# A spectral image operator's pixel part, worked in pairs of PSUM banks with the roots taken on packed rows

### What is the reference?

```python
h = layer_norm(x @ fc0_w + fc0_b, ln0_g, ln0_b)      # over 32 channels
for i in range(4):
    x1 = spectral_conv(h, w1, w2)                    # rfft2, 12 x 12 modes twice, mixed, irfft2
    x2 = einsum('bchw,oc->bohw', h, conv_w[i]) + conv_b[i]
    h = layer_norm(x1 + x2, ln_g[i], ln_b[i])        # over the channels of a pixel
    if i < 3:
        h = gelu(h)
h = gelu(h @ fc1_w + fc1_b)
h = gelu(h @ fc2_w + fc2_b)
return (h @ fc3_w + fc3_b)[..., 0]
```

### What was edited?

The pixel part works in eight pairs of chunks. The inverse w transform has its table for two image rows on 64 rows of the array (12 modes padded to 16), so two such matmuls, on the upper and the lower half of the array, write two banks; the convolution is two matmuls of 512 columns on every second pair of image rows. ScalarE evicts the pair with its bias to Z and squares it from there. Four matmuls of 32 output rows each put the means of four groups of 256 pixels into four column groups of one bank, ScalarE takes the root on 128 x 256, VectorE corrects it there in three small operations, and four matmuls of 64 rows spread it over two banks. VectorE then multiplies Z by it. The corrected root is minus twice the root, which the factor -0.5 in the gain takes up. Finish (GELU or the identity, with gain and shift) and the transposes go by pairs, and the w transform waits for all eight.

```diff
-    iw = np.zeros((HBLK, MODES, 2, HBLK, SIDE))
+    iw = np.zeros((2, 2, 16, 2, 2, SIDE))
     weight = np.where(ky == 0, 1.0, 2.0)[:, None] / PIX
-    for h in range(HBLK):
-        iw[h, :, 0, h] = weight * np.cos(aw).T
-        iw[h, :, 1, h] = -weight * np.sin(aw).T
+    for h in range(2):
+        iw[:, h, :MODES, 0, h] = weight * np.cos(aw).T
+        iw[:, h, :MODES, 1, h] = -weight * np.sin(aw).T
+    gather = np.zeros((TILE_IMG, CH, TILE_IMG, 8))
+    spread = np.zeros((2, 2, 2, TILE_IMG, 8, TILE_IMG, CH))
+    for b in range(TILE_IMG):
+        gather[b, :, b] = 1.0 / CH
+        for half in range(2):
+            spread[half, :, half, b, 0, b] = 1.0
...
-            dve.tensor_scalar(q("gain"), q("gain"), -1.0, None, ALU.mult).then_inc(negated, 1)
+            dve.tensor_scalar(q("gain"), q("gain"), -0.5, None, ALU.mult).then_inc(negated, 1)
...
-        YB, VB = 5, 3
-        LAG = 2
+        NP = 8
+        PAIR = 2 * CHUNK
+        PER_T = PIX // PAIR
+        CASE = CHUNK // 2
+
+
+        FINISH_AT = {6: range(0, 4), NP + 1: range(4, NP)}
+        TURN_AT = {7: range(0, 3), 8: range(3, 4), NP + 2: range(4, NP)}
...
-        T = sb("T", [P, TILES, SIDE, MODES, 2])
+        T = sb("T", [P, TILES, SIDE, 16, 2])
         TT = sb("TT", [P, TILES, N_HBLK, P])
-        SQ = sb("SQ", [P, YB, CHUNK])
-        RS = sb("RS", [P, YB, CHUNK])
+        SQ = sb("SQ", [P, 4, CHUNK])
+        RS = sb("RS", [P, 4, CHUNK])
...
+        def part(A, p):
+
+            g, q = p // PER_T, p % PER_T
+            return A[:, g, PAIR * q:PAIR * q + PAIR]
+
+        def rows_by_two(A, p):
+
+            return part(A, p).rearrange("p (k e n) -> p e k n", e=2, n=2 * SIDE)
+
+        roots = RS[:, :, :].rearrange("p (o a) (b n) -> p o (a b) n", o=2, b=2)
...
-            def norm(n, make):
-
-                for c in range(NCH + LAG):
-                    if c < NCH:
-                        if c >= YB:
-                            pe.wait_ge(scaled, n * NCH + c - YB + 1)
-                        make(c).then_inc(y_done, 1)
-                    if c >= LAG:
-                        v = c - LAG
-                        if v >= VB:
-                            pe.wait_ge(corrected, n * NCH + v - VB + 1)
-                        pe.wait_ge(sq_done, n * NCH + v + 1)
-                        pe.matmul(PS[:, YB + v % VB, :], t("mean"), SQ[:, v % YB, :], start=True, stop=True).then_inc(var_done, 1)
+            def norm(n, make, case_free=None):
+
+                for s in range(NP + 2):
+                    if s < NP:
+                        if s >= 2:
+                            pe.wait_ge(y_kept, n * NP + s - 1)
+                        make(s).then_inc(y_made, 1)
+                    if 1 <= s <= NP:
+                        p = s - 1
+                        if p < 2 and case_free is not None:
+                            case_free(4 + p)
+                        if p >= 2:
+                            pe.wait_ge(rooted, n * NP + p - 1)
+                        pe.wait_ge(squared, n * NP + p + 1)
+                        for j in range(4):
+                            frm = SQ[:, 2 * (p % 2) + j // 2, CASE * (j % 2):CASE * (j % 2) + CASE]
+                            mm = pe.matmul(PS[32 * j:32 * j + 32, 4 + p % 2, 0:CASE], t("gather"), frm, start=True, stop=True)
+                        mm.then_inc(var_made, 1)
+                    if s >= 2:
+                        p = s - 2
+                        if p == 0 and case_free is not None:
+                            case_free(6)
+                            case_free(7)
+                        if p >= 1:
+                            pe.wait_ge(norm_done, n * NP + p)
+                        pe.wait_ge(rooted, n * NP + p + 1)
+                        for half in range(2):
+                            for e in range(2):
+                                rows = slice(64 * e, 64 * e + 64)
+                                mm = pe.matmul(PS[:, 6 + e, CASE * half:CASE * half + CASE], t(f"spread{half}")[rows, :], roots[rows, p % 2, 3, :], start=True, stop=True)
+                        mm.then_inc(spread_made, 1)
 
             def first(octet):
-                def make(c):
-                    pe.wait_ge(pix_split, octet * NCH + c + 1)
-                    return pe.matmul(PS[:, c % YB, :], fc0c[:, :], pixels(PIXELS, c), start=True, stop=True)
+                def make(p):
+                    pe.wait_ge(pix_split, octet * NCH + 2 * p + 2)
+                    for e in range(2):
+                        mm = pe.matmul(PS[:, 2 * (p % 2) + e, :], fc0c[:, :], rows_by_two(PIXELS, p)[:, e, :, :], start=True, stop=True)
+                    return mm
                 return make
...
-                pe.wait_ge(turned, it * HALVES + TILES)
-                pe.wait_ge(scaled, n * NCH)
-                pe.wait_ge(corrected, n * NCH)
+                pe.wait_ge(turned, (it + 1) * NP)
                 pe.sem_inc(passed, 1)
                 for group in range(GROUPS):
-                    along_w(group, 0)
-                pe.wait_ge(turned, (it + 1) * HALVES)
-                pe.sem_inc(passed, 1)
-                for group in range(GROUPS):
-                    along_w(group, 1)
+                    for v in range(2):
+                        along_w(group, v)
...
-                def both(c):
-
-                    if c < YB:
-                        bank_kept(c)
-                    if LAG <= c < LAG + VB:
-                        bank_kept(YB + c - LAG)
-                    v, g, j = c // (TILES * JN), c // JN % TILES, c % JN
-                    table = t("iw")[0:HBLK * KRI, :].rearrange("p (h w) -> p h w", w=SIDE)[:, :, WIDE * v:WIDE * v + WIDE]
+                def both(p):
+
+                    if p < 2:
+                        bank_kept(2 * p)
+                        bank_kept(2 * p + 1)
+                    g, q = p // PER_T, p % PER_T
+                    for e in range(2):
+                        pe.matmul(PS[:, 2 * (p % 2) + e, :], conv[:, :], rows_by_two(Z, p)[:, e, :, :], start=True, stop=False)
                     for k in range(4):
-                        block = PS[:, c % YB, P * k:P * k + P]
-                        pe.matmul(block, conv[:, :], pixels(ZT, c)[:, HBLK * k:HBLK * k + HBLK, :], start=True, stop=False)
-                        mm = pe.matmul(block, TT[0:HBLK * KRI, g, 4 * j + k, :], table, start=False, stop=True)
+                        for e in range(2):
+                            rows = slice(64 * e, 64 * e + 64)
+                            mm = pe.matmul(PS[:, 2 * (p % 2) + e, P * k:P * k + P], TT[rows, g, 4 * q + k, :], t("iw")[rows, :], start=False, stop=(k == 3))
                     return mm
 
-                norm(n, both)
+                norm(n, both, bank_kept)
...
-                def finish(k):
-                    act.wait_ge(norm_done, n * NCH + JN * (k + 1))
-                    act.activation(half_of(ZT, k), half_of(ZT, k), func, bias=vecs[:, 2:3], scale=vecs[:, 1:2]).then_inc(z_done, 1)
-
                 act.wait_ge(vecs_ready, n + 1)
-                for c in range(NCH + LAG):
-                    if c < NCH:
-                        act.wait_ge(y_done, n * NCH + c + 1)
-                        if c >= YB:
-                            act.wait_ge(norm_done, n * NCH + c - YB + 1)
-                        act.activation(SQ[:, c % YB, :], PS[:, c % YB, :], ACT.Square, bias=vecs[:, 0:1]).then_inc(sq_done, 1)
-                    if c >= LAG:
-                        v = c - LAG
-                        act.wait_ge(var_done, n * NCH + v + 1)
-                        act.activation(RS[:, v % YB, :], PS[:, YB + v % VB, :], ACT.Abs_reciprocal_sqrt, bias=epsb[:, 0:1]).then_inc(root_done, 1)
-                        act.wait_ge(root_done, n * NCH + v + 1)
-                        act.activation(SQ[:, v % YB, :], RS[:, v % YB, :], ACT.Square, bias=epsb[:, 1:2], scale=0.5 ** 0.5).then_inc(half_square_done, 1)
-                    for k in range(HALVES):
-                        if FINISH_AT[k] == c and func is not None:
-                            finish(k)
+                for s in range(NP + 2):
+                    if s < NP:
+                        act.wait_ge(y_made, n * NP + s + 1)
+                        two = PS[:, 2 * (s % 2):2 * (s % 2) + 2, :].rearrange("p e (k n) -> p e k n", n=P)
+                        act.activation(rows_by_two(Z, s), two, ACT.Identity, bias=vecs[:, 0:1]).then_inc(y_kept, 1)
+                        act.wait_ge(y_kept, n * NP + s + 1)
+                        act.activation(SQ[:, 2 * (s % 2):2 * (s % 2) + 2, :].rearrange("p a n -> p (a n)"), part(Z, s), ACT.Square, bias=epsb[:, 1:2]).then_inc(squared, 1)
+                    if 1 <= s <= NP:
+                        p = s - 1
+                        act.wait_ge(var_made, n * NP + p + 1)
+                        if p >= 2:
+                            act.wait_ge(rooted, n * NP + p - 1)
```

(84 more changed lines are left out.)

### What does the profiler show before the change?

The page is one execution under the profiler, slowest core; times in us unless marked ns, Lnnn a source line. Parts: engine busy times, 40 slices in busy tenths (PEclk is TensorE's granted clock), DMA queues, the critical chain, the costliest instruction groups (busy, mean ns, idle before and its releaser), DMA issues. The chain is left out here.

```text
span 7316.5 us, 158908 instructions
## 1 busy us (share of the span) xinstructions
PE 5840.0 (80%) x64322; PEld 3879.1 (53%) x64322; DVE 3925.4 (54%) x5799; ACT 3820.7 (52%) x6527; POOL 252.3 (3%) x36
## 2 busy tenths in 40 slices
PE   4887887887887878879878939999996657994775
PEld 3664754745746646737736713333332446993553
DVE  6666566566556665665565560000003675554888
ACT  3555556455555565575465536666665224442342
POOL 0000000000000000000000000000000000000000
PEclk9888888888888888888888879999998676775887
DMA  2101101101111101101101110000000000000000
GB/s 87 47 31 54 54 24 54 54 25 54 54 40 64 51 28 54 51 28 54 51 28 53 51 31 2 2 2 2 2 2 1 0 0 3 5 5 14 0 0 13
DMA packets 31643, 214.11 MB, mean 29 GB/s; under 512 B 20144, under 2 KB 24624, under 8 KB 25520
## 3 DMA queue, kind: packets, MB, share of 16 engines
q1 hardware_dynamic: 30960, 204.36, 7.2%
HBM read 198.68 MB, written 6.93 MB: 28 GB/s over the span
## 5 line engine op out<-in xcount | busy, mean ns | idle before, releaser
L1071 ACT ACTIVATE E<-att_ps 128x512 f32<-128x512 f32 x1278 | 750.3, 593 | 356.9 <-PE att_ps L1022 356.7
L357 PE MATMUL PS<-SQ,tab 128*128 128x512 f32 x1280 | 748.6, 675 | 183.9 <-ACT SQ L516 96.0
L455 PE MATMUL PS<-tab,TT 96*128 96x128 f32 x4096 | 791.2, 274 | 0.0
L454 PE MATMUL PS<-Z,conv_now 128*128 128x128 f32 x4096 | 790.0, 274 | 0.0
L454 PEld LDWEIGHTS PS<-Z,conv_now 128*128 128x128 f32 x4096 | 650.5, 190 | 200.2 <-issue 192.5
L1034 PE MATMUL att_ps<-E,X 64*64 64x512 f32 x5112 | 727.6, 607 | 27.2 <-ACT E L1071 17.6
L579 DVE SCALAR_TENSOR_TENSOR Z<-PS,vecs_now,RS 128x512 f32<-128x512 f32 x640 | 478.8, 748 | 501.4 <-ACT RS L520 500.1
L1022 PE MATMUL att_ps<-queries,XP 64*64 64x512 f32 x5112 | 727.2, 597 | 23.9 <-issue 13.6
L455 PEld LDWEIGHTS PS<-tab,TT 96*128 96x128 f32 x4096 | 619.9, 191 | 0.0
L516 ACT ACTIVATE SQ<-PS,vecs_now 128x512 f32<-128x512 f32 x640 | 434.2, 681 | 253.5 <-PE PS L455 204.9
L1086 DVE COPY sums_feature<-att_ps 128x512 f32<-128x512 f32 x18 | 12.5, 692 | 935.6 <-PE att_ps L1034 935.6
(11 more groups left out here) (256 smaller groups left out, 10408.6 us busy)
## 6 DMA issues: line engine op xcount, KB each, us to landing
WS<-in_spec SPq DMA_DIRECT2D x32, 4608.0 KB, 14.8
ZW<-in_pix SPq DMA_DIRECT2D x9, 4096.0 KB, 13.4
HML<-in_weights SPq DMA_DIRECT2D x1, 2760.0 KB, 9.5
result<-H SPq DMA_DIRECT2D x1, 2240.0 KB, 12.0
hid<-in_txt SPq DMA_DIRECT2D x4, 308.0 KB, 3.9
att<-mha_of SPq DMA_DIRECT2D x64, 17.8 KB
att<-mha_of SPq DMA_DIRECT2D x64, 17.5 KB
hid<-TT SPq DMA_DIRECT2D x64, 16.0 KB
```

What stands on the lines that cost most here:

```text
L357: pe.matmul(PS[:, YB + v % VB, :], t("mean"), SQ[:, v % YB, :], start=True, stop=True).then_inc(var_done, 1)
L454: pe.matmul(block, conv[:, :], pixels(ZT, c)[:, HBLK * k:HBLK * k + HBLK, :], start=True, stop=False)
L455: mm = pe.matmul(block, TT[0:HBLK * KRI, g, 4 * j + k, :], table, start=False, stop=True)
L1071: act.activation(E[:, j % 4, :], ps[:, j % 4, :], ACT.Exp, accum_out=SUM[:, j, bass.ds(n, 1)]).then_inc(weighed, 1)
```

### How fast was the old version?

| | |
|---|---|
| time, median of 3 runs (lowest to highest) | 7321.06 us (7317.29 to 7336.42) |
| profiled execution, its own time | 7318.27 us |
| its span | 7316.5 us |
| mean granted TensorE clock | 0.849 |
| TensorE matmuls busy | 5840.0 us (80%) |
| VectorE busy | 3925.4 us (54%) |
| ScalarE busy | 3820.7 us (52%) |
| GpSimd busy | 252.3 us (3%) |

### What happened to the run time?

New time over old: 1.0097, so slower.

The changed kernel takes 7393.68 us (median of 4 runs, 7390.45 to 7403.12); the kernel before, in the runs beside it, 7321.21 us. The ratio is 1.0097, with a 95% interval of 1.008 to 1.0115: it became slower by about 72 us, where 132 us less were forecast.

The account below looks back on a forecast made before the run. TensorE was taken to bound the Fourier layers' pixel part, ScalarE and VectorE the first norm. Gains of 56 (first norms), 52 (last layers) and 24 us (GELU layers) sum to 132: 7,190 us, range 7,060 to 7,320.

Parts of the forecast that it names:

- The first norm: In each octet's first norm, ScalarE needs 2.7 us a pair instead of 4.2; gain 7 us, 56 in eight octets.
- Side by side on the array: TensorE in the pixel part: row halves and column groups overlap, so a pair takes about 4.15 us with loads, not 5.28.
- The GELU layers: Pixel part to transposes: turns end at 754 instead of 758.6; less the exposed transform, 1 us each, 24 in all.
- the walk: Stepping through a GELU layer's order: four finishes, two table loads delay the last pair; turns 0 to 2 its roots.
- The bare w transform: Behind the last transposes: the first halves' w transform no longer runs under the tail; minus 4 us.
- The last layer: Last layer of each octet: 9 us of matmuls saved, 2.5 lost filling the deeper pipeline: 6.5, in all 52.
- The strongest rival: GELU layers: finishes and turns before the last pair's deep chain cost 8 us more each, giving 7,380 us; slower 0.11.

### Why was the prediction wrong?

**The outcome.** The kernel became 72 us slower (7394 us instead of 7321) because what it saved on TensorE in a GELU layer was lost at the end of the same stage, and the w transform, which before began under the transposes, now stands bare and on a cold TensorE behind them. The pixel part's matmuls take 34.3 us a layer instead of 39.9, but the time from the last of them to the last transpose grew from 17.5 to 23.1 us, and the stage takes 57.47 us instead of 57.45. From the last transpose to the mode mixing a GELU layer then takes 20.76 us instead of 18.74. With the same stretch behind the first norm that is 55 us in all, the largest of the terms that are left; the first norm itself adds 29 us, and the last layer, which has neither GELU nor transposes, gives back 21. With the early start of the w transform put back (the left image halves first, under the transposes of the right ones) the kernel took 7356 us instead of 7394, so this alone is about half of the loss. With all finishes and transposes moved to the end it took 7334 us, and its operator part, the span up to the last fc1 matmul, was as long as that of the kernel before (4284 and 4281 us in the profiled runs).

The forecast was 132 us less: 56 from the first norms, 24 from the GELU layers and 52 from the last layers, the bare w transform charged at 4 us a layer. It was off by 204 us. The first norm makes 117 of them and the end of the GELU stage 111; the last layer makes 31, the w transform was charged 73 too much, and the rest is rounding and other stretches.

**Side by side on the array: right, but 0.5 us too cheap.** A pair was forecast at 4.15 us and takes 4.63. The halves and column groups do overlap: the sixteen records of the inverse transform, 1,024 columns in all, end within 1.09 us, where 1,024 columns of the convolution take 1.91. Gather, spread, convolution and inverse transform cost 0.57, 1.06, 1.91 and 1.09 us where 0.44, 0.87, 1.74 and 0.88 had been set, at a full granted clock (1.00 from 724 to 746 us). Of these 0.7 us the forecast had charged 0.22 as loads. They lie where one part follows another: the first steps of a part are about 0.1 us longer than those in its middle. The Trainium skill, "TensorEngine Tiling (Array Packing)", section Tiling Modes, says that a change of the tiling mode drains TensorE. A pair has four such changes, and the trace is in line with it in that the lost time lies at them; no run here separates the drain from the weight loads.

**The first norm: one of the two steps that failed.** The forecast took eight pairs at 2.7 us, ScalarE working without a pause, and let the transposes end 42 us behind ScalarE's start. In the octet that it had walked they end 55.5 us behind it, against 52.4 before. ScalarE is not the bound there: it waits for the matmul of a new pair, 0.7 to 2.4 us and once, behind the stall told below, 8.76. VectorE and TensorE wait for each other in turn (VectorE's and then TensorE's timeline; L598 is the multiply, L601 the first step of a root, L383 the spread):

```profile
642.05 1.22 DVE L598 TENSOR_TENSOR Z<-Z,PS 128x1024 f32<-128x1024 f32 x1 [1.32 <-PE PS L383]
643.19 0.42 DVE L601 SCALAR_TENSOR_TENSOR RS<-PS,RS 128x256 f32<-128x256 f32 x1
...
645.84 1.22 DVE L598 TENSOR_TENSOR Z<-Z,PS 128x1024 f32<-128x1024 f32 x1 [1.32 <-PE PS L383]
```

```profile
644.67 1.14 PE L383 MATMUL PS<-RS,tab 64*128 64x256 f32 x8 [1.55 <-DVE RS L605]
```

VectorE corrects a pair's root only behind the multiply of the pair before, TensorE's next spread waits for that root, the next multiply waits for that spread, and a new pair's matmul stands in TensorE's program behind it. A pair takes 3.79 us so, at a full clock (1.00 from 640 to 650 us), and 4.73 us where the spread runs at the half clock (2.08 us instead of 1.14). The kernel before did a chunk in 1.90 us here (VectorE's timeline, its first operation on two chunks):

```profile
618.34 0.74 DVE L579 SCALAR_TENSOR_TENSOR Z<-PS,vecs_now,RS 128x512 f32<-128x512 f32 x1
...
620.24 0.74 DVE L579 SCALAR_TENSOR_TENSOR Z<-PS,vecs_now,RS 128x512 f32<-128x512 f32 x1
```

That is 3.8 us a pair, so the pace of this stage did not fall at all. In seven of the eight octets a GpSimd instruction also stops VectorE for 5.8 to 7.1 us in the middle, as it did in the kernel before for 7.0 to 7.7. The forecast walked the new order from nothing and left this stall out, while the time that it compared with contained it. By estimate from these rows the pace (seven steps, 1.1 us more each) and the stall (7.1 us) make up the 14 us that were missing. With eight octets the stage was forecast 88 us shorter and became 29 us longer. No run changed its pace: with the early transposes moved forward it took 61.95 us and with finishes and transposes last 62.52, instead of 61.88, so neither order shortens it.

**The GELU layers: the other step that failed, the tail too short in the walk.** The transposes were forecast to end 53 us after the first matmul, and end after 57.5. About three of the missing microseconds are the slower pace up to the last pair (by estimate six pairs at 0.48 us). The others are not divided: a cold spread takes 2.08 us and a finish of 1,024 columns 1.16 us, where half of one of 2,048 takes 1.04 in the kernel before. The queue that the walk had found, transposes of early pairs in front of the last pair's roots, was the lesser part: with these transposes moved into VectorE's wait of 5.1 us the stage shortened by only 1.0 us, for the last two pairs go one after the other through root, spread and multiply, 4.7 us each. With the finishes taken out of ScalarE's way the last multiply ended 11.2 us after the last matmul instead of 18.6, and the stage shortened by 3.0 us, the rest being taken up by transposes that then came last. The place of finishes and transposes cost the kernel before as well: there the same move gave 20 us, here about 50 (by the ratios, 0.3% and 0.7%). How the remaining growth of the tail divides between the series of the last two pairs and the cold TensorE was not settled.

**The bare w transform: seen, and set too high.** 4 us a layer were charged, and the stretch from the last transpose to the mixing grew by 2.0 us in a GELU layer and 0.8 us behind the first norm. 2.6 us more pass until U, the transpose behind the w transform, begins; 0.6 us of them come back before the mixing in a GELU layer and 1.9 us behind the first norm, at a granted clock from U to the mixing of 0.91 instead of 0.81 over all layers. The price is also one of the clock: with the left image halves' part of the transform left out, the changed kernel's operator was no shorter, and that of the kernel before 30 us longer. There the left part cost nothing, and with it TensorE ran from the last transpose to U at a clock of 0.98 instead of 0.50.

**The last layer: right in direction.** 6.5 us were forecast (9 saved on matmuls, 2.5 lost in filling the deeper pipeline) and 2.65 measured: the matmuls became 5.6 us shorter from first to last, and the tail behind them grew from 8.0 to 10.9 us. The saving was set too high; the loss came near its size, in the tail.

**The strongest rival** named a queue of finishes and transposes ahead of the last pair's deep chain, 7,380 us. It came nearest to the result, and its mechanism is in the trace: a table load and four finishes keep ScalarE for 5.8 us (744.56 to 750.40) while the last pair waits for its eviction. The walk had charged for this queue, but at too small a price. That the rival's time came within 14 us is luck: it put 8 us more on a GELU layer, where the stage missed by 4.6, and nothing on the first norm.

### What carries over to other kernels?

A stage on several engines that is shortened on one of them should be costed in two parts, the paced part and the tail behind the last piece; here the first shrank and the second grew by the same 5.6 us. The pace itself is that of the longest ring of waits: in the first norm ScalarE's 2.7 us a pair had been taken, and the turns of VectorE and TensorE gave 3.79. Before a forecast for a stage is compared with its measured time, the stalls in that time have to be put into the forecast too. Work that ran hidden in a wait also kept TensorE's clock up for what followed here, so its removal was charged twice.

### What did the runs show of the hardware?

A GpSimd operation stopped some VectorE operations and not others. In the first norm GpSimd works from 627.39 us on (timelines of GpSimd and VectorE):

```profile
627.39 7.87 POOL L350 TENSOR_TENSOR WS<-WS,tab 128x4608 f32<-128x4608 f32 x1 [239.98 <-DMA WS<-in_spec]
```

```profile
627.98 0.42 DVE L601 SCALAR_TENSOR_TENSOR RS<-PS,RS 128x256 f32<-128x256 f32 x1
628.43 7.11 DVE L603 TENSOR_TENSOR RS<-RS 128x256 f32<-128x256 f32 x1
635.57 0.43 DVE L605 SCALAR_TENSOR_TENSOR RS<-RS 128x256 f32<-128x256 f32 x1
```

L601, with one operand in PSUM, runs in 0.42 us beside it; L603, with both in SBUF, takes 7.11 us, where it otherwise takes 0.42, and ends 0.3 us behind GpSimd. The kernel before shows the same on L588, also with both operands in SBUF: 7.67 us instead of 0.68. The Trainium skill, "SBUF — State Buffer", section Who interferes with whom, says that a VectorE instruction with two SBUF inputs contends with a GpSimd instruction that reads SBUF, and one with at most one does not, outside certain faster modes; both traces agree.

Leaving out half of the w transform's matmuls made the kernel before slower, 7358 us instead of 7318, 30 us of it in the operator: the stretch from the last transpose to the mixing took 20.17 us instead of 18.74, at a granted clock of 0.50 instead of 0.98 until the first U transpose.
